# An attention kernel whose softmax division moves one pair later, with a third set of copies

## What was changed

There are three sets of copies in place of two; the third lies in `obrep`, which holds the output bias during the first half and is not read in the second. VectorE divides pair p-3 in pair p in place of p-2, and a copy waits for the division of three pairs before. SyncE stores pair p's inverse as before, but spreads it only in its round for pair p+1, after that pair's sums. ScalarE makes the inverse of pair 62 after the last step of pair 63 (step 8 in place of 5). VectorE divides pairs 61 and 62 after the last copies, where before both were divided ahead of them. The four output fills of tile 7 stand in its pairs 3, 4, 5, 6 in place of 2, 3, 5, 6.

```diff
-DIVIDE_AT = 5
+DIVIDE_AT = 8
@@ buffers
-    ava = [wfr[:, 4096 + i * 2048: 5120 + i * 2048].bitcast(F32) for i in range(2)]
-    avb = [wfr[:, 5120 + i * 2048: 6144 + i * 2048].bitcast(F32) for i in range(2)]
+    ava = [wfr[:, 4096 + i * 2048: 5120 + i * 2048].bitcast(F32) for i in range(2)] + [obrep[:, 0:512]]
+    avb = [wfr[:, 5120 + i * 2048: 6144 + i * 2048].bitcast(F32) for i in range(2)] + [obrep[:, 512:1024]]
@@ pair_fills, tile 7
-            return o_fill(NT - 2, 0) + 2 * (2, 3, 5, 6).index(pr) if pr in (2, 3, 5, 6) else None
+            return o_fill(NT - 2, 0) + 2 * (pr - 3) if 3 <= pr < 7 else None
@@ sync_program
+        def spread_inverse(p):
+            i = p % 2
+            sp.wait_ge(inv_st[i], 16 * (p // 2 + 1))
+            if p >= 2:
+                sp.wait_ge(attn_done, 2 * (p - 1))
+            for h in range(2):
+                sp.dma_start(out=rec[i][64 * h:64 * h + 64, :],
+                             in_=inv_scr[p, h:h + 1, :].broadcast_to((64, 512))).then_inc(rec_ld[i], 16)
+
         for p in range(NPAIR - 2):
...
-                             in_=av[i][row:row + 1, :].rearrange("o (p j) -> o p j", j=4)
+                             in_=av[p % 3][row:row + 1, :].rearrange("o (p j) -> o p j", j=4)
                              ).then_inc(sums_ld[i], 16)
+            if p >= 1:
+                spread_inverse(p - 1)
             sp.wait_ge(inverted, p + 1)
             sp.dma_start(out=inv_scr[p].rearrange("h (p j) -> p h j", j=4),
                          in_=inverse[i].rearrange("p (h j) -> p h j", h=2)).then_inc(inv_st[i], 16)
-            sp.wait_ge(inv_st[i], 16 * (p // 2 + 1))
-            if p >= 2:
-                sp.wait_ge(attn_done, 2 * (p - 1))
-            for h in range(2):
-                sp.dma_start(out=rec[i][64 * h:64 * h + 64, :],
-                             in_=inv_scr[p, h:h + 1, :].broadcast_to((64, 512))).then_inc(rec_ld[i], 16)
+        spread_inverse(NPAIR - 3)
@@ vector_program (the division and ScalarE's divide index the copies by p % 3 too)
-            if p >= 2:
-                v.wait_ge(attn_done, 2 * (p - 1))
-            v.tensor_copy(ava[p % 2], bank(4)).then_inc(av_evac, 1)
-            v.tensor_copy(avb[p % 2], bank(5)).then_inc(av_evac, 1)
+            if p >= 3:
+                v.wait_ge(attn_done, 2 * (p - 2))
+            v.tensor_copy(ava[p % 3], bank(4)).then_inc(av_evac, 1)
+            v.tensor_copy(avb[p % 3], bank(5)).then_inc(av_evac, 1)
...
-                if p >= 2:
-                    scale_heads(p - 2)
+                if p >= 3:
+                    scale_heads(p - 3)
                 if p >= 1 and by_scratch(p - 1):
                     invert_sums(p - 1)
-                if p == NPAIR - 1:
-                    scale_heads(p - 1)
         take_weighed(NPAIR - 1)
+        scale_heads(NPAIR - 3)
+        scale_heads(NPAIR - 2)
         scale_heads(NPAIR - 1)
```

## The program it belongs to

```python
xn = _layernorm(x, axis=-1)
x = x + attn(xn, q_w, k_w, v_w, o_w, o_b, unity_scale) + ffn(xn, W_r, W_k, W_v, mu_r, mu_k)

# attn: 16 heads of 64
q = q * sigmoid(unity_scale)
scores = einsum('bhqd,bhkd->bhqk', q, k) / sqrt(D)
allowed = (j % 4 == 0) | (abs(i - j) <= 8)
attn = softmax(where(allowed, scores, -inf), axis=-1)
out = einsum('bhqk,bhkd->bhqd', attn, v)
return out @ o_w + o_b

# ffn
r = sigmoid(xr @ W_r.T);  k = xk @ W_k.T          # xr, xk mix each row with the one before it
out = r * (square(relu(k)) @ W_v.T)
```

## Where the time went without the edit

| | us |
|---|---|
| three runs | 1386.15, 1403.99, 1521.65 (median 1403.99) |
| profiled execution, device time | 1390.55 |
| span of its slowest core (core 6) | 1389.0 |
| spans of the eight cores | 1362.7 to 1389.0 |
| busy in the span: TensorE / ScalarE / VectorE / GpSimd | 1236.1 / 770.2 / 639.4 / 174.2 |

### One profiled run, no edit

One profiled execution on the slowest core, in us unless ns is written; L12 is line 12 of the kernel. 1 busy time (PEld: TensorE's weight loads), 2 busy tenths in 40 slices (PEclk: granted clock), 3 DMA queues, 4 the chain that ended last, 5 costly groups with the idle time before them and its releaser, 6 DMA issues.

```text
span 1389.0 us, 26685 instructions; the slowest of 8 cores (1362.7 to 1389.0 us)
## 1 busy us (share of the span) xinstructions
PE 1236.1 (89%) x9285; PEld 598.1 (43%) x9344; DVE 639.4 (46%) x1027; ACT 770.2 (55%) x982; POOL 174.2 (13%) x191
## 2 busy tenths in 40 slices
PE   2569999999999999997988979889989979989896
PEld 1234444444444444443444434444444445545342
DVE  7522837373837383432233333443344534444343
ACT  1222424242424242322887768778877868878782
POOL 3101111111112021121000001001000101100001
PEclk9789999999999999998999999999999999999998
DMA  9993334342425161753614435345344344443334
GB/s 203 183 171 130 140 110 160 101 169 93 177 81 189 50 217 53 173 180 115 122 33 98 105 85 118 100 92 127 100 114 104 102 102 125 124 107 73 76 75 169
DMA packets 97074, 168.26 MB, mean 121 GB/s; under 512 B 41398, under 2 KB 52662, under 8 KB 95668
## 3 DMA queue, kind: packets, MB, share of 16 engines
q0 software_dynamic: 27648, 86.50, 23.9%
q1 hardware_dynamic: 69300, 80.06, 21.0%
HBM read 123.02 MB, written 57.93 MB: 130 GB/s over the span
## 4 chain that ended last, share of the span: by engine, by line
PE 47%; DMA 38%; DVE 4%; issue 4%; SPq 3%; another core or an unknown queue 1%; ACT 1%; POOL 1%; DVEq 0%; POOLq 0%; ACTq 0%
PE ps L694 37%; DMA B<-inv_scr 14%; DMA inv_scr<-B 13%; DMA B<-W 6%; DMA W<-v_w 3%; PE ps L832 3%; SPq L315 2%; PE ps L771 2%; DVE W L562 2%; PE ps L821 1%; DMA B<-x 1%; DVE W L560 1%; PE ps L893 1%; PE ps L753 1%
## 5 line engine op out<-in xcount | busy, mean ns | idle before, releaser
L674 ACT ACTIVATE W<-ps 128x1024 bf16<-128x1024 f32 x512 | 501.6, 1024 | 133.7 <-PE ps L843 118.6
L832 PE MATMUL ps<-W,vs 64*128 64x512 bf16 x2048 | 327.9, 393 | 60.4 <-DVE W L545 59.6
L694 PE MATMUL ps<-W,B 128*128 128x512 bf16 x1509 | 337.2, 382 | 27.9 <-DMA W<-wv_t 13.6
L694 PEld LDWEIGHTS ps<-W,B 128*128 128x128 bf16 x1536 | 150.6, 98 | 209.7 <-issue 34.7
L694 PE MATMUL ps<-B,W 128*128 128x512 bf16 x995 | 227.2, 383 | 8.9 <-DMA W<-k_w 7.4
L560 DVE TENSOR_TENSOR W<-W,B 64x512 bf16<-64x512 f32 x64 | 43.7, 683 | 315.7 <-DMA B<-inv_scr 311.3
L832 PEld LDWEIGHTS ps<-W,vs 64*128 64x128 bf16 x2048 | 99.3, 95 | 161.1 <-issue 122.9
L694 PEld LDWEIGHTS ps<-B,W 128*128 128x128 bf16 x1024 | 100.2, 99 | 127.4 <-issue 12.0
L771 PE MATMUL ps<-W 64*128 64x512 bf16 x896 | 133.1, 379 | 1.9 <-DVE B L538 1.9
L771 PE MATMUL ps<-B,W 64*128 64x512 bf16 x896 | 133.0, 378 | 0.0
L648 ACT ACTIVATE B<-ps 128x512 f32<-128x512 f32 x64 | 38.2, 597 | 153.9 <-PE ps L694 148.1
(11 more groups left out here) (74 smaller groups left out, 996.8 us busy)
## 6 DMA issues: line engine op xcount, KB each, us to landing
B<-x SPq DMA_DIRECT2D x64, 512.0 KB, 4.9
y_scr<-B POOLq DMA_DIRECT2D x32, 512.0 KB, 3.3
B<-y_scr POOLq DMA_DIRECT2D x32, 512.0 KB, 5.6
out<-B POOLq DMA_DIRECT2D x32, 512.0 KB, 4.7
B<-inv_scr SPq DMA_DIRECT2D x124, 128.0 KB, 4.1
v_scr<-B SPq DMA_DIRECT2D x24, 384.0 KB, 2.4
B<-v_scr POOLq DMA_DIRECT2D x27, 324.0 KB, 5.6
xnT_scr<-B SPq DMA_DIRECT2D x8, 1024.0 KB, 10.0
```

Of the source, the lines that this page charges most:

```text
L674: a.activation(pbuf[g % 4], src, AF.Exp).then_inc(e_done, 1)
L694: inst = pe.matmul(bank(group_bank(n)), weights(i), moving(i), start=(i == 0), stop=(i == 7))
L832: inst = pe.matmul(bank(4 + h), vs[rows, g * 1536 + pr * 192 + 64 * h: g * 1536 + pr * 192 + 64 * h + 128], pbuf[g % 4][rows, h * 512:(h + ...
```

## Forecast, written ahead of the run

The prediction took the attention half to be paced by the inverse's store-and-spread round trip, not an engine. 1390.55 - 82.0 (attention) + 6.0 (tail) + 5 (late sums) = 1319.5, so 1320 us; forecast 1303 to 1345 (0.70), wider range 1303 to 1362.

## On the chip

The kernel now needs 4.6% less time.

The changed kernel takes 1320.40 us in the median (1313.01 to 1323.14), the kernel before 1395.07 with the runs made beside it: a ratio of **0.9543, 95% interval [0.9464, 0.9622]**. Now and then an execution of either kernel runs at a lower TensorE clock on one half of the chip and is some per cent longer (1521.65 before); the ratios leave these out. The profiled execution took 1313.01, its slowest core, core 5, 1311.5 against 1389.0 before.

The account below looks back on a forecast made before the run.

Parts of the forecast that it names:

- late sums: Attention half: sums reaching the reciprocal late, mostly at tile starts, hold back VectorE's copies and TensorE: +5 us, bounds 0 and 7.
- The division's wait goes: Attention half: the 311 us of VectorE waiting before the division vanish, so intervals fall to TensorE's or ScalarE's limit: -82.0 us.
- The four attention terms: Savings in attention: tiles 1 to 6 -65.75, tile 0 -7.57, tile 7 to pair 62 -6.39, last interval -2.32 us.
- The tail: After the last copies: TensorE awaits the divisions of pairs 61 and 62, +4.2 us, then runs near half clock, +1.8.
- rival B: Attention pairs: late sums take the spread's place, 11.03 us a pair instead of 9.83, 50 us in all: 1365 us; chance 0.16.
- The rule of the Trainium skill: Sums gather: a semaphore's increment lands only after all earlier writes of the same DMA engine, so sums wait behind bulk loads.
- Rival C: Attention pairs: the spread stays late, pairs keep their length and the tail is added: 1396 us; chance 0.09.
- rival D: Attention pairs: sums become a longer loop than the old one, 2% slower from 11.4 us a pair; chance 0.05.

Follow-up runs that it names:

- the tail split: Changed kernel with output sums starting on the five pairs already divided, then pairs 61 and 62, pair 63 last: 1320.13 us, ratio 0.9405 beside 0.944 for the changed kernel.
- control: The changed kernel itself, unaltered, run again on the same chip beside the run without the round trip: ratio 0.9455, profiled at 1333.81 us.

## Afterwards

### Why the prediction was right

The predicted 1320 us met the median, and the mechanism is the one forecast, but that it met the median to within 1 us is in part luck. From the profiled execution before to the one after, the fall was to be 71 us and was 77.5, as the 5 us for late sums were all but absent there; in the median their place is taken by a scatter of 0 to 23 us that comes to about as much. Step by step:

- *The division's wait goes, and pairs fall to TensorE's 9.83 us.* The four attention terms were to bring -82.0; the four stretches went from 696.60 to 614.91, **-81.7**. Each term is within 0.6 us: -65.2 for -65.75 in tiles 1 to 6, -7.5 for -7.57, -6.3 for -6.39, -2.8 for -2.32. The undisturbed stretch of the old trace told the new pace to a hundredth (9.83 and 9.84). The run without any round trip shows that no more was to be had (614.1 to 614.4). That the gain exceeds the waits is as forecast too: in tiles 1 to 6 TensorE's idle time fell by 51.8 us (53.10 to 1.28), its busy time by 13.4 (484.49 to 471.14), as its granted clock rose from 0.96 to 1.00.
- *The tail, +6.0.* From the begin of the last copies to the end of the span it went from 24.3 to 29.9 us, **+5.6**; the start 4.41 us behind the copies and the half clock are where the text put them, and the tail split removed both.
- *Late sums, +5.* This step missed. In the profiled execution the term was 0.3 us (614.91 against the 614.57 to which the terms add up); in others it was up to 23 us on the slowest core. It was priced as a constant, mostly at tile starts; it is a state that, in the profiles, two neighbouring cores fall into together, for some executions or stretches, and that hits any pair with loads. The median hides this: without the round trip the time is some 1314, and the runs of the changed kernel lie from 1313 to 1334. So the mechanism of rival B, given 0.16, is at work in many executions, at 0 to 23 of the 50 us that it was priced.
- *The rule of the Trainium skill, "DMA: Bandwidth & Descriptors", section on queues, rings and completion order.* The runs agree with it in the main: with no bulk transfer in flight the sums landed 2.0 us after their issue, with one that landed 8 to 12 us later 8.5, though 36 of those 66 landed ahead of the transfer. They don't tell its ordered semaphore write from a plain sharing of the DMA engines.
- *Rival C* (no effect) fell with the waits; *rival D* (a longer loop) needed 11.4 us in the mean and the worst core of a control stood at 10.1 us an interval. Its ground, "only one observed L reaches 10.86", holds for the rows alone: in the earlier trace rows the reciprocal at 825.88 comes 15.9 us behind copies that began at 810.02, and in the old trace as a whole five of the 18 reciprocals that waited for sums came later than 10.86 us, with the old spread's wait ahead of the sums. But a slower kernel was close by: with SyncE's order alone the time rose by 2%. The text had not asked what either half does by itself.
- The remaining 1.4 us of the 77.5 by which the span fell lie ahead of the first copies (668.06 and 666.69), in the unchanged half.

### What to carry to other kernels

Cut the old trace at a repeating instruction and look for an undisturbed stretch: its period told the pace after the stall was gone, better than the sum of waits did (59.6 us of shown waits stood for 81.7 us). When a chain of small DMAs paces a loop, list every loop that runs through its queue; here two had to be opened together, and opening one alone made it 2% faster or 2% slower. Don't tie bulk loads to an event that the bulk can delay: tie them to the engine that sets the pace.

### What the runs showed of the hardware that was not expected

A small gather on SyncE's queue (2 KB) landed 2.0 us after its issue when no transfer of GpSimd was in flight, and 8.3 and 8.8 us after it when a load of 832 KB had left 2 us ahead. Late states come on neighbouring cores together, in every profile of the changed kernel and its variants that had them (2 with 3 and 6 with 7 in the control, 0 with 1 in the tail split, 2 with 3 in its second profile, 0, 1, 4 and 5 with the loads behind the reciprocal), which points to something that neighbours share; what it is was not tried. One run without a profile departs from it: a tail split with core 6 at 1313.6 us and core 7 at 1301.5. And both a late and a nearly undisturbed pace can hold for a whole attention half in the same program, as cores 2 and 3 beside 6 and 7 showed with the spread behind its store.
